# Attention as split fp32r products: query-heads and query split too, the normed tokens streamed from DRAM

## The chip, the cores and the metric

The kernel runs on one core of one Trainium2 chip. The metric is the device time of one execution in microseconds (us); lower is better. Engines are named as in the profile: PE is TensorE, DVE is VectorE, ACT is ScalarE, POOL is GpSimd and SP is SyncE, which here only issues DMAs.

## What is computed

Two layers of gated attention and feed-forward on 4 x 512 tokens of width 512. The change touches the first sublayer only, with everything in float32:

```python
q_hk  = (layernorm(x) @ Wq.T).reshape(B, S, H, K)           # 16 heads of 128
q_big = rope(einsum('bshk,hkq->bshq', q_hk, w_kc_q))        # 384 latent columns
q_r   = einsum('bshq,hqr->bhsr', q_big, W_qr)
k_r   = einsum('bld,hdr->bhlr', rope(ctx), W_kr)
attn  = softmax(einsum('bhsr,bhlr->bhsl', q_r, k_r))
ctx_c = einsum('bhsl,bld->bhsd', attn, rope(ctx))
x     = x + tanh(g) * (ctx_c folded with w_kc_kv and Wo)
```

Beside it two other parts run in the same phase: a top-153 search of a 512 x 512 affinity for the second layer, and the look-up of 4-bit-indexed feed-forward weights through one-hot products. The later sublayers (a SwiGLU, a mix, 64 experts) are not touched.

## The kernel before

**phase_prepare** (L144) normalizes x (DVE, L368), transposes 16 tiles of it on PE (L294) into banks 6 and 7 and evicts them on ACT (L326) into xT, 8 KB x 4 per partition, which stays in SBUF for the whole attention. Meanwhile it folds weights for 16 heads (w1 by L279 and L316, w2 by L282 and L318) and computes 16 tiles of affinities (L286, L323) into a buffer of two tiles. SP stores, batch after batch, four aff tiles (L236), then four heads of w1 and of w2 (L239, L240); ACT writes aff tile h only when the store of tile h-2 has landed.

**phase_attention** (L386) does 64 units, 16 heads x 4 batches, unit u = 4h + b. The order on each engine is written out by hand, in a loop over heads whose body has the four units; head 0 and head 15 stand outside the hardware loop. In body u PE does (L776 to L808): four transposes of attn of unit u-1 (turn, L737), the look-up (L748), context of u-1 (L755), **query** of u (L716), outputs 0 and 1 of u-1, scores 0 and 1 of u, **q_heads** of u+1 (L682), scores 2, the first two latent products of u+1, scores 3, and the last latents between outputs 2 and 3. q_heads and query are plain fp32 matmuls, 4 and 3 of them; latent, scores and output already are split products (L114): both operands are cut into a high part (rounded to fp32r) and a low part (the rest), and hi*hi + lo*hi + hi*lo are three fp32r matmuls.

The cutting is work of the other engines. ACT copies a high part, DVE or POOL subtracts it from the value: qp and q from PSUM (ACT L577, L581; DVE L899), ctx (ACT copies twice, L604 and L605, POOL subtracts, L547), wc and w2 once a head (ACT L634, POOL L543), from a common buffer part_raw that SP loads. ACT also evicts the transposes (L597) and the look-up (L612), and does the exps (L588), each after DVE's row maximum (L840); scores j waits for exp j-2, as the two score banks alternate. DVE does the rope products (L824, L834), which POOL adds into qrot (L510, L515), the residual adds (L850), the one-hot of the next unit (spread, L889) and the top-k in between. attn has two buffers, by b % 2.

SP's queue (L471 to L499) loads per head wq, wc, w1, w2, indices and affinities, and for each unit eight replications of index rows into idxr (L467, 132 KB each); a replication waits until the one-hot before it has been made from idxr. It is one in-order queue: whatever waits in it holds what follows.

Of the kernel before, what the change touches and what calls it, by code (L numbers as in the profile page):

```python
# [31 lines left out]
P = 128  # L32
# [111 lines left out]
def phase_prepare(nc, a, x_sb, xT, kvT, kv, ident, g):  # L144


    with ExitStack() as stack:
        sb, banks, sem = scoped(nc, stack)
        GROUP = HEADS // BATCH
        assert HEADS == TILES  # L150
        ctxT = sb("ctxT", [P, T])
# [24 lines left out]
        flat = xT[:, :, :].rearrange("p k t -> p (k t)")  # L176
# [31 lines left out]
        s_lut = sem("s_lut")  # L208
        s_idx0h = sem("s_idx0h")
# [3 lines left out]
        def _(sp):  # L213
# [31 lines left out]
            sp.wait_ge(s_fout, 32 * BATCH + 16)  # L245

# [13 lines left out]
        def _(pe):  # L260
# [10 lines left out]
            for n in range(BATCH):  # L271
# [17 lines left out]
                for t in range(n * SEQ_T, (n + 1) * SEQ_T):  # L289
                    pe.wait_ge(s_xn, t + 1)  # L290
                    if t >= 2:
                        pe.wait_ge(s_out, t - 1)
                    for k in range(KT):
                        tr = pe.transpose(ps[6 + t % 2][:, k * P:(k + 1) * P], xn[:, t % 4, k * P:(k + 1) * P],  # L294
                                          ident[:, :])
                    tr.then_inc(s_tr, 1)

        @block.scalar
        def _(act):
# [13 lines left out]
            for n in range(BATCH):  # L313
# [10 lines left out]
                for t in range(n * SEQ_T, (n + 1) * SEQ_T):  # L324
                    act.wait_ge(s_tr, t + 1)
                    act.activation(xT[:, :, t * P:(t + 1) * P],  # L326
                                   ps[6 + t % 2][:, :].rearrange("p (k c) -> p k c", k=KT), ACT.Copy)\
                        .then_inc(s_out, 1)

        @block.vector  # L330
        def _(dve):
# [24 lines left out]
            ch = Chain(dve, s_ch)  # L356
            for b in range(BATCH):
# [28 lines left out]
def phase_attention(nc, a, x_sb, xT, kvT, kv, ident, g):  # L386

    with ExitStack() as stack:
        sb, banks, sem = scoped(nc, stack)
        rot = sb("rot", [P, 2 * QT, SEQ])  # L390
        wq = sb("wq", [P, KT, HK])
        part_raw = sb("part_raw", [P, DIM])
        wc = sb("wc", [P, 2, 4 * P], F32R)
        w1 = sb("w1", [P, D_CQ])
# [3 lines left out]
        qrot = sb("qrot", [P, QT, SEQ])  # L398
        qp = sb("qp", [P, 2, SEQ], F32R)
        attn = sb("attn", [P, 2, SEQ_T, SEQ])  # L400
# [26 lines left out]
        names = """rot_in  # L427
            wq_in wc_in w1_in w2_in aff_in idx_in
# [5 lines left out]
            wc_hi wc_lo w2_hi w2_lo q_lo qp_lo ctx_lo""".split()  # L434
# [16 lines left out]
        def _(sp):  # L451
# [4 lines left out]
            wq_f = wq[:, :, :].rearrange("p k n -> p (k n)")  # L456

# [12 lines left out]
            def weights(h):  # L470

                need(sp, s["q_full"], h * 4)
                load(wq_f, a["wq"], h, "wq_in")
                need(sp, s["w2_hi"], h)
                need(sp, s["w2_lo"], h)
                load(part_raw[:, :], a["wc"], h, "wc_in")
                if isinstance(h, int) and h == 0:
                    sp.dma_start(rot[:, :, :], a["rot"]).then_inc(s["rot_in"], 16)
                replicate(h, 0)
                need(sp, s["qp_full"], h * 4)  # L480
                load(w1[:, :], a["w1"], h, "w1_in")
                replicate(h, 1)
                sp.wait_ge(s["wc_hi"], h + 1)
                sp.wait_ge(s["wc_lo"], h + 1)
                stand(sp)
                load(part_raw[:, :], a["w2"], h, "w2_in")

                if not (isinstance(h, int) and h == HEADS - 1):
                    need(sp, s["idx_cast"], h)
                    stand(sp)  # L490
                    load(idx[:, :], a["idx"], h + 1, "idx_in")
                need(sp, s["kept_made"], h)
                need(sp, s["tanh_done"], h)
                load(aff[:, :], a["aff"], h, "aff_in")
                for b in range(2, BATCH):
                    replicate(h, b)

            def body(h):
                weights(h)  # L499
# [4 lines left out]
        def _(pool):  # L504
            def ab_add(u):

                need(pool, s["qp_full"], u)
# [31 lines left out]
            def low_part(w, raw, name, h):  # L539

                pool.wait_ge(s[name + "_in"], h * 16 + 16)
                pool.wait_ge(s[name + "_hi"], h + 1)
                pool.tensor_tensor(w[:, 1, :], raw[:, :], w[:, 0, :], ALU.subtract).then_inc(s[name + "_lo"], 1)  # L543
# [5 lines left out]
            low_part(wc, part_raw, "wc", 0)  # L549
            ab_add(0)  # L550
            c_add(0)

            def body(h):
                for b in range(BATCH):
                    u = h * 4 + b
                    if b == 1:
                        low_part(w2, part_raw, "w2", h)
                    if b == 3 and not (isinstance(h, int) and h == HEADS - 1):
                        low_part(wc, part_raw, "wc", h + 1)
                    if b == 0 and not (isinstance(h, int) and h == HEADS - 1):  # L560
                        cast_indices(h)
                    lut_add(h, b)
                    if not (isinstance(h, int) and u == 0):
                        ctx_low(u - 1)
                    if not (isinstance(h, int) and u == UNITS - 1):
# [7 lines left out]
        def _(act):  # L573
# [9 lines left out]
            def exps(u, b, js):  # L583
                for j in js:
                    act.wait_ge(s["max_done"], u * 4 + j + 1)
                    if j == 0:
                        need(act, s["t_full"], u * 4 - 4)
                    act.activation(attn[:, b % 2, j, :], ps_s[j % 2][:, :], ACT.Exp, bias=nmax[:, b % 2, j:j + 1],  # L588
# [42 lines left out]
            def high_part(w, raw, name, h, last_read, n):  # L631
                act.wait_ge(s[name + "_in"], h * 16 + 16)
                need(act, s[last_read], n)
                act.activation(w[:, 0, :], raw[:, :], ACT.Copy).then_inc(s[name + "_hi"], 1)  # L634

            high_part(wc, part_raw, "wc", 0, "cc_full", 0)
            evac_q(0)

            def body(h):
                for b in range(BATCH):  # L640
                    u = h * 4 + b
                    first = isinstance(h, int) and u == 0
                    last = isinstance(h, int) and u == UNITS - 1
                    if b == 1:
                        high_part(w2, part_raw, "w2", h, "o_full", h * 16)
                    if b == 3 and not last:
                        high_part(wc, part_raw, "wc", h + 1, "cc_full", h * 8 + 8)
# [27 lines left out]
        def _(pe):  # L675
            def q_heads(u, b, h):

                if b == 0:
                    pe.wait_ge(s["wq_in"], h * 16 + 16)
                need(pe, s["qp_evac"], u)  # L680
                for k in range(KT):
                    mm = pe.matmul(ps_q[:, :], wq[:, k, :], xT[:, k, b * SEQ:(b + 1) * SEQ],  # L682
                                   start=(k == 0), stop=(k == KT - 1))
                mm.then_inc(s["q_full"], 1)

            def latent(u, b, h, which, rs=(0, 1)):

                if which == 0 and 0 in rs:
                    if b == 0:
                        pe.wait_ge(s["wc_hi"], h + 1)  # L690
                        pe.wait_ge(s["wc_lo"], h + 1)
# [14 lines left out]
            def query(u, b, h):  # L706

                if b == 0:
                    pe.wait_ge(s["w1_in"], h * 16 + 16)
                need(pe, s["o_add"], u * 4 - 4)  # L710
                for t in range(QT):
                    if t < 2:
                        pe.wait_ge(s["ab_add"], u * 2 + t + 1)
                    else:
                        pe.wait_ge(s["c_add"], u + 1)
                    mm = pe.matmul(ps_q[:, :], w1[:, t * P:(t + 1) * P], qrot[:, t, :],  # L716
                                   start=(t == 0), stop=(t == QT - 1))
# [10 lines left out]
            def turn(u, b, j):  # L728
# [7 lines left out]
                for l in range(SEQ_T):  # L736
                    tr = pe.transpose(ps_t[j % 3][:, l * P:(l + 1) * P], attn[:, b % 2, j, l * P:(l + 1) * P],  # L737
# [21 lines left out]
            def output(u, b, h, j):  # L759
                if j == 0:  # L760
                    if b == 0:
                        pe.wait_ge(s["w2_hi"], h + 1)
                        pe.wait_ge(s["w2_lo"], h + 1)
# [1025 lines left out]
def build(nc, a):  # L1789

    with ExitStack() as stack:
# [15 lines left out]
        with nc.sbuf_tensor("x_sb", [P, TILES, DIM], F32) as x_sb:  # L1807
            with nc.sbuf_tensor("xT", [P, KT, T], F32) as xT:
                with nc.sbuf_tensor("kvT", [P, 2, T], F32R) as kvT, nc.sbuf_tensor("kv", [P, TILES, D_C], F32) as kv:
                    phase_prepare(nc, a, x_sb, xT, kvT, kv, ident, g)  # L1810
                    phase_attention(nc, a, x_sb, xT, kvT, kv, ident, g)
# [81 lines left out]
```

## Time and profile before

| | us |
|---|---|
| median of 3 runs | 2710.62 (2707.54 to 2713.13) |
| the profiled execution | 2716.91 |
| its span, first to last instruction | 2714.7 |
| PE busy | 2516.6 (93%) |
| DVE busy | 2033.5 (75%) |
| ACT busy | 1152.9 (42%) |
| POOL busy | 1128.6 (42%) |

Busy shares are averages over phases with different limits: the attention phase runs from about 114 to 1578 us, and what its units cost is read from a unit, not from these shares. PE's own records are its matmuls; an fp32 matmul is two records, an fp32r matmul is one. The end of a matmul is modelled, so its rate is read from start to start. PEclk is the clock granted to PE as a share of 2.4 GHz. In a row of a timeline the bracket gives the idle time of the engine before it and what ended it.

### The profile page before, as it was taken

The page shows a single profiled execution, that of the slowest core. Times are in us where ns is not written, and L with a number is a line of the kernel's source. Part 1 is how long each engine was busy: PE and PEld are TensorE (multiplying, and loading weights), DVE is VectorE, ACT ScalarE, POOL GpSimd, SP SyncE. Part 2 cuts the span into 40 slices and gives each one's busy share as a digit, 9 for nine tenths or more (in the row PEclk, how much of TensorE's full clock was granted, in tenths as well). Part 3 has the DMA queues.
Part 4 walks back from the last instruction along what each step waited for, and adds up shares of the span by engine and source line. Part 5 has one row for each costly group of instructions (what it writes and reads, how often), then busy time and mean ns, then how long its engine had stood idle before and what let it go on. Part 6 is the DMA issues. An engine that isn't in the chain of part 4 may idle for free. (4 is left out here: it accounts for less than half of the span.)

```text
span 2714.7 us, 45373 instructions
## 1 busy us (share of the span) xinstructions
PE 2516.6 (93%) x14424; PEld 1823.3 (67%) x14424; DVE 2033.5 (75%) x3428; ACT 1152.9 (42%) x2091; POOL 1128.6 (42%) x1001
## 2 busy tenths in 40 slices
PE   3789999999999999999999979999965999999997
PEld 1346565556555555555556668877855999999997
DVE  4268888888888888888888834576557888888885
ACT  2433343333333333333334333333313666666664
POOL 0023333333333333333333334433514777777774
PEclk7889999999999999999999989999977999999999
DMA  8635443544344434443444140101106999999996
GB/s 262 210 62 103 91 68 73 92 87 83 62 88 86 90 60 83 86 90 60 83 94 87 21 173 0 47 0 46 47 31 215 265 271 268 267 268 269 267 268 119
DMA packets 151958, 335.61 MB, mean 124 GB/s; under 512 B 42640, under 2 KB 62480, under 8 KB 143120
## 3 DMA queue, kind: packets, MB, share of 16 engines
q1 hardware_dynamic: 81056, 242.82, 36.9%
q0 software_dynamic: 28672, 67.13, 11.1%
q10 hardware_dynamic: 42096, 24.25, 3.2%
q8 instruction: 40, 0.66, 0.1%
q14 instruction: 94, 0.77, 0.1%
HBM read 262.41 MB, written 71.70 MB: 123 GB/s over the span
## 5 line engine op out<-in xcount | busy, mean ns | idle before, releaser
L510 POOL TENSOR_TENSOR qrot<-prod 128x512 f32<-128x512 f32 x128 | 162.1, 1290 | 770.3 <-DVE prod L824 770.3
L588 ACT ACTIVATE attn<-ps_s,nmax 128x512 f32<-128x512 f32 x256 | 174.9, 685 | 375.9 <-DVE nmax L840 375.9
L1570 POOL DMA_INDIRECT out<-y_e,rows x128 | 223.8, 1748 | 88.9 <-issue 38.4
L682 PE MATMUL ps_q<-xT,wq 128*128 128x512 f32 x512 | 237.2, 607 | 9.2 <-DMA wq<-in_wq 9.2
L755 PE MATMUL ps_t<-attnT,kv 128*128 128x512 f32 x512 | 236.8, 605 | 0.7 <-ACT attnT L597 0.7
L870 DVE MAX8 top<-left 128x8 f32<-128x512 f32 x304 | 210.2, 691 | 19.8
L872 DVE MATCH_REPLACE8 left<-top,left 128x512 f32<-128x512 f32 x288 | 194.7, 676 | 0.0
L1559 POOL DMA_INDIRECT xg<-via_xn,rows x128 | 145.7, 1139 | 88.0 <-PE ps_xg L1613 48.3
L840 DVE TENSOR_REDUCE nmax<-ps_s 128x1 f32<-128x512 f32 x256 | 172.8, 684 | 9.0 <-PE ps_s L123 3.1
L716 PE MATMUL ps_q<-qrot,w 128*128 128x512 f32 x384 | 177.5, 599 | 0.0
L682 PEld LDWEIGHTS ps_q<-xT,wq 128*128 128x128 f32 x512 | 100.0, 196 | 111.2 <-issue 96.2
L824 DVE TENSOR_TENSOR prod<-ps_r,rot 128x512 f32<-128x512 f32 x256 | 164.2, 684 | 0.0
L119 PE MATMUL ps_s<-kvT,qp 128*128 128x512 f32 x256 | 132.6, 518 | 32.4 <-DVE qp L899 31.4
L597 ACT ACTIVATE attnT<-ps_t 128x512 f32<-128x512 f32 x256 | 132.1, 601 | 64.8 <-PE ps_t L737 63.9
L755 PEld LDWEIGHTS ps_t<-attnT,kv 128*128 128x128 f32 x512 | 92.0, 189 | 94.0 <-issue 91.8
L850 DVE SCALAR_TENSOR_TENSOR x_sb<-ps_t,rsum,x_sb 128x512 f32<-128x512 f32 x192 | 141.3, 736 | 11.6 <-issue 10.6
L119 PE MATMUL ps_tgu<-xgT,cut_g 128*128 128x256 f32 x512 | 145.4, 284 | 1.4 <-ACT xgT L1668 1.4
L123 PE MATMUL ps_tgu<-xgT,cut_g 128*128 128x256 f32 x512 | 145.2, 284 | 0.3 <-DVE xgT L1747 0.3
L120 PE MATMUL ps_tgu<-xgT,cut_g 128*128 128x256 f32 x512 | 144.6, 282 | 0.0
L119 PE MATMUL ps_tgu<-xgT,cut_u 128*128 128x256 f32 x512 | 143.9, 281 | 0.0
L120 PE MATMUL ps_tgu<-xgT,cut_u 128*128 128x256 f32 x512 | 143.9, 281 | 0.0
L123 PE MATMUL ps_tgu<-xgT,cut_u 128*128 128x256 f32 x512 | 143.6, 280 | 0.0
(233 smaller groups left out, 6869.7 us busy)
## 6 DMA issues: line engine op xcount, KB each, us to landing
idxr<-via_idxh SPq DMA_DIRECT2D x512, 132.0 KB, 5.2
raw_g<-in_w_gate SPq DMA_DIRECT2D x64, 512.0 KB, 6.1
raw_u<-in_w_up SPq DMA_DIRECT2D x64, 512.0 KB, 7.8
raw_d<-in_w_down SPq DMA_DIRECT2D x64, 512.0 KB, 5.7
idx<-in_idx SPq DMA_DIRECT2D x16, 528.0 KB, 7.4
via_lutgu<-w_gu ACTq DMA_DIRECT2D x16, 352.0 KB, 4.4
fold<-in_woT ACTq DMA_DIRECT2D x4, 1024.0 KB, 21.1
x_sb<-in_x SPq DMA_DIRECT2D x4, 1024.0 KB, 19.3
```

The source lines that it names most:

```text
L119: pe.matmul(out, a_hi, b_hi, start=start, stop=False)
L120: pe.matmul(out, a_lo, b_hi, start=False, stop=False)
L123: return pe.matmul(out, a_hi, b_lo, start=False, stop=stop)
L588: act.activation(attn[:, b % 2, j, :], ps_s[j % 2][:, :], ACT.Exp, bias=nmax[:, b % 2, j:j + 1], accum_out=esum[:, b % 2, j:j + 1]).then_i ...
L682: mm = pe.matmul(ps_q[:, :], wq[:, k, :], xT[:, k, b * SEQ:(b + 1) * SEQ], start=(k == 0), stop=(k == KT - 1))
L716: mm = pe.matmul(ps_q[:, :], w1[:, t * P:(t + 1) * P], qrot[:, t, :], start=(t == 0), stop=(t == QT - 1))
L755: mm = pe.matmul(ps_t[1][:, :], kv[:, b * SEQ_T + l, :], attnT[:, l, :], start=(l == 0), stop=(l == SEQ_T - 1))
L824: ins = dve.tensor_tensor(prod[:, t, :], ps_r[r][:, :], rot[:, tab, :], ALU.mult)
L840: dve.tensor_reduce(nmax[:, b % 2, j:j + 1], ps_s[j % 2][:, :], AX, ALU.max, negate=True)\
L870: dve.max(top8[:, :], src[:, :]).then_inc(s["topk"], 1)
L872: dve.match_replace(left[:, :], top8[:, :], src[:, :], LOWEST).then_inc(s["topk"], 1)
L1570: pool.indirect_dma_start(a["acc"][:, :], bass.IndirectOffsetOnAxis(ap=rows[:, qq, n:n + 1], axis=0), y[:, qq % 2, n, :], None, compute_op ...
```

## The change

- q_heads and query become split products: 12 fp32r matmuls for 4 fp32 ones, and 9 for 3. The weights wq and w1 are cut once a head (ACT high_part, POOL low_part), qrot once a unit in three tiles (ACT query_high, POOL query_low) into a new buffer qcut.
- The normed tokens are cut in the prepare phase: ACT's eviction writes the high part, a new DVE subtract the low part. They no longer stay in SBUF: each batch (2 MB) is stored to DRAM, and in the attention phase SP loads the 2 MB of a unit in four DMAs into the one buffer xs, once q_heads of the unit before has read it.
- Two raw buffers, a (wc, w2) and b (wq, w1), take the place of part_raw; SP's order of loads is written anew.
- attn has one buffer instead of two; exps of u wait for the transposes of u-1.
- On POOL ctx_low now stands ahead of the look-up's adds, and cast_indices moves from unit b=0 to b=1.

The core of the diff, engine by engine:

```diff
 # phase_prepare, SP, in the loop over batches n, after the aff stores
+                sp.wait_ge(s_out, (n + 1) * SEQ_T)
+                sp.wait_ge(s_xlo, (n + 1) * SEQ_T)
+                sp.dma_start(a["xs"][n], xs[:, n % 2, :, :, :].rearrange("p c k t -> p (c k t)").bitcast(F32))\
+                    .then_inc(s_xs, 16)
 # phase_prepare, PE, before the transposes of tile t >= 2
-                        pe.wait_ge(s_out, t - 1)
+                        pe.wait_ge(s_xlo, t - 1)
 # phase_prepare, DVE
+            def low_x(t):
+                dve.wait_ge(s_out, t + 1)
...
+                dve.tensor_tensor(xs[:, half, 1, :, part], ps[6 + t % 2][:, :].rearrange("p (k c) -> p k c", k=KT),
+                                  xs[:, half, 0, :, part], ALU.subtract).then_inc(s_xlo, 1)
...
+                    if t % SEQ_T > 0:
+                        low_x(t - 1)
+                low_x(b * SEQ_T + SEQ_T - 1)
 # phase_attention, SP
+            def tokens(u, b):
+                need(sp, s["q_full"], u)
+                for c in range(4):
+                    part = slice(c * 2 * SEQ, (c + 1) * 2 * SEQ)
+                    sp.dma_start(xs_flat[:, part], a["xs"][b][:, part])\
+                        .then_inc(s["xs_in"], 16)
+            load(raw["b"][:, :], a["wq"], 0, "b_in")
+            tokens(0, 0)
+            load(raw["a"][:, :], a["wc"], 0, "a_in")
+            sp.dma_start(rot[:, :, :], a["rot"]).then_inc(s["rot_in"], 16)
+            replicate(0, 0)
+            sp.wait_ge(s["b_lo"], 1)
+            load(raw["b"][:, 0:D_CQ], a["w1"], 0, "b_in")
+            load(aff[:, :], a["aff"], 0, "aff_in")
+            replicate(0, 1)
+            tokens(1, 1)
             def body(h):
+                for b in range(BATCH):
+                    if b == 0:
+                        sp.wait_ge(s["a_lo"], h * 2 + 1)
+                        load(raw["a"][:, :], a["w2"], h, "a_in")
...
+                    if b == 1 and more:
+                        sp.wait_ge(s["b_lo"], h * 2 + 2)
+                        load(raw["b"][:, :], a["wq"], h + 1, "b_in")
+                    if b == 2 and more:
+                        sp.wait_ge(s["a_lo"], h * 2 + 2)
+                        load(raw["a"][:, :], a["wc"], h + 1, "a_in")
+                    if b < 2 or more:
+                        replicate(h + (b + 2) // BATCH, (b + 2) % BATCH)
+                    if b == 3 and more:
+                        sp.wait_ge(s["b_lo"], h * 2 + 3)
+                        load(raw["b"][:, 0:D_CQ], a["w1"], h + 1, "b_in")
+                    if b < 2 or more:
+                        tokens(u + 2, (b + 2) % BATCH)
+                    if b == 3 and more:
+                        sp.wait_ge(s["kept_made"], h + 1)
...
+                        load(aff[:, :], a["aff"], h + 1, "aff_in")
 # phase_attention, POOL, unit u
                     if b == 1:
+                        low_part(w2, "a", h * 2 + 2)
+                    for t in range(QT):
+                        query_low(u, t)
+                    if not first:
+                        ctx_low(u - 1)
+                    if b == 3 and more:
+                        low_part(wq, "b", h * 2 + 3)
+                        low_part(wc, "a", h * 2 + 3)
+                        low_part(w1, "b", h * 2 + 4)
+                    if b == 1 and more:
                         cast_indices(h)
                     lut_add(h, b)
 # phase_attention, ACT, unit u
+                    if b == 3 and more:
+                        high_part(wq, "b", h * 2 + 3, "q_full", h * 4 + 4)
+                        high_part(wc, "a", h * 2 + 3, "cc_full", h * 8 + 8)
+                    query_high(u, 0)
                     if not first:
                         evac_back(u - 1)
+                    query_high(u, 1)
                     evac_lut(u)
+                    query_high(u, 2)
                     if not first:
                         evac_ctx(u - 1)
                     evac_qp(u)
+                    if b == 3 and more:
+                        high_part(w1, "b", h * 2 + 4, "qp_full", h * 4 + 4)
                     exps(u, b, (0, 1))
 # phase_attention, PE
             def q_heads(u, b, h):
                 if b == 0:
+                    pe.wait_ge(s["b_hi"], h * 2 + 1)
+                pe.wait_ge(s["xs_in"], u * 64 + 64)
...
+                for part, other in ((0, 0), (0, 1), (1, 0)):
+                    if part == 1 and b == 0:
+                        pe.wait_ge(s["b_lo"], h * 2 + 1)
+                    for k in range(KT):
+                        mm = pe.matmul(ps_q[:, :], wq[:, part, k * HK:(k + 1) * HK], xs[:, other, k, :],
...
             def query(u, b, h):
+                for part, other in ((0, 0), (1, 0), (0, 1)):
+                    for t in range(QT):
+                        if part == other == 0:
+                            pe.wait_ge(s["qr_hi"], u * QT + t + 1)
+                        if other == 1:
+                            pe.wait_ge(s["qr_lo"], u * QT + t + 1)
+                        mm = pe.matmul(ps_q[:, :], w1[:, part, t * P:(t + 1) * P], qcut[:, other, t, :],
...
```

high_part waits for the load's semaphore, then for the last reader of the old weights; low_part waits for high_part's. query_high waits for the rope add of its tile and for the query before.

## Rows read from the trace of the kernel before

**Rows 1.** Windows: stretch; us, busy PE, PEld, DVE, ACT, POOL (records), PEclk, DMA share, GB/s
```profile
800.00:1200.00 400.00, 390.89 (x1922) 236.96 (x1922) 334.06 (x594) 155.52 (x337) 132.22 (x139) 1.00 0.44 79
```
**Rows 2.** Timeline of all engines, one unit (b=3): start us, us, engine, line
```profile
833.74 2.09 PE L737 MATMUL ps_t<-ident,attn 128*128 128x128 f32 x16
...
840.10 2.74 PE L716 MATMUL ps_q<-qrot,w 128*128 128x512 f32 x6
...
840.14 1.31 DVE L889 TENSOR_SCALAR onehot<-idxr,g_which 128x4224 bf16<-128x4224 bf16 x1
...
840.79 0.59 ACT L605 ACTIVATE ctx<-ps_t 128x512 fp32r<-128x512 f32 x1
...
841.46 1.27 POOL L547 TENSOR_TENSOR ctx<-ctx_raw,ctx 128x512 fp32r<-128x512 f32 x1 [1.81 <-ACT ctx L605]
...
842.78 0.50 PE L119 MATMUL ps_t<-w,ctx 128*128 128x512 f32 x1
...
843.67 3.81 SPq L467 DMA_DIRECT2D idxr<-via_idxh  x8
...
845.83 3.59 PE L682 MATMUL ps_q<-xT,wq 128*128 128x512 f32 x8
846.23 0.69 ACT L588 ACTIVATE attn<-ps_s,nmax 128x512 f32<-128x512 f32 x1 [2.75 <-DVE nmax L840]
...
849.49 0.39 PE L120 MATMUL ps_s<-kvT,qp 128*128 128x512 f32 x1
...
850.17 0.69 DVE L899 TENSOR_TENSOR qT<-ps_q,qT 128x512 fp32r<-128x512 f32 x1
...
852.63 0.39 PE L119 MATMUL ps_t<-w,ctx 128*128 128x512 f32 x1
...
854.44 0.39 PE L123 MATMUL ps_q<-w,ctx 128*128 128x512 f32 x1
...
855.58 1.68 PE L737 MATMUL ps_t<-ident,attn 128*128 128x128 f32 x13
```
**Rows 3.** Groups of lines, PE: query's matmuls
```profile
L716 PE MATMUL ps_q<-qrot,w 128*128 128x512 f32 x384 | 177.5, 599 | 0.0
```
**Rows 4.** Timeline of DVE in another unit (b=1)
```profile
799.93 0.69 DVE L899 TENSOR_TENSOR qp<-ps_q,qp 128x512 fp32r<-128x512 f32 x1 [1.98 <-ACT qp L581]
...
806.58 0.69 DVE L899 TENSOR_TENSOR qT<-ps_q,qT 128x512 fp32r<-128x512 f32 x1 [0.48 <-ACT qT L577]
```
**Rows 5.** Timeline of all engines, 865 to 869, a unit b=0
```profile
865.99 1.31 DVE L889 TENSOR_SCALAR onehot<-idxr,g_which 128x4224 bf16<-128x4224 bf16 x1
...
867.52 1.35 SPq L467 DMA_DIRECT2D idxr<-via_idxh  x3
...
868.03 0.49 PE L119 MATMUL ps_s<-kvT,qp 128*128 128x512 f32 x1 [1.81 <-DVE qp L899]
```
**Rows 6.** DMA issues: KB each, median us from issue to landing
```profile
part_raw<-via_w SPq DMA_DIRECT2D x16, 256.0 KB, 6.6
...
w<-via_w SPq DMA_DIRECT2D x16, 192.0 KB, 2.9
```
**Rows 7.** Windows, as rows 1, after two idle times of PE
```profile
1999.97:2002.00 2.03, 2.03 (x5) 1.65 (x6) 0.00 (x0) 0.00 (x0) 0.00 (x0) 0.50 0.00 0
868.03:872.00 3.97, 3.97 (x12) 2.36 (x13) 3.87 (x8) 1.45 (x4) 0.00 (x0) 1.00 1.00 158
```
**Rows 8.** Timeline of PE in a later phase: the longer of those idle times
```profile
1999.97 0.79 PE L119 MATMUL ps_o<-dn,hcut 128*128 128x512 f32 x1 [6.13 <-DVE hcut L1446]
```
**Rows 9.** Timeline of SP's queue in the prepare phase and at its end
```profile
65.82 0.44 SPq L239 DMA_DIRECT2D via_w<-fold  x1
...
106.28 0.43 SPq L239 DMA_DIRECT2D via_w<-fold  x1
...
114.20 0.35 SPq L453 DMA_DIRECT2D wq<-in_wq  x1
```
**Rows 10.** Timeline of ACT in the prepare phase: an affinity tile written
```profile
75.53 0.60 ACT L323 ACTIVATE affo<-prep 128x512 f32<-128x512 f32 x1 [0.17 <-PE prep L286]
```

More of the change, by code:

```diff
@@ L390, in phase_attention @@
         rot = sb("rot", [P, 2 * QT, SEQ])
-        wq = sb("wq", [P, KT, HK])
-        part_raw = sb("part_raw", [P, DIM])
+        xs = sb("xs", [P, 2, KT, SEQ], F32R)
+        raw = {m: sb("raw_" + m, [P, DIM]) for m in "ab"}
+        wq = sb("wq", [P, 2, KT * HK], F32R)
         wc = sb("wc", [P, 2, 4 * P], F32R)
-        w1 = sb("w1", [P, D_CQ])
+        w1 = sb("w1", [P, 2, D_CQ], F32R)
         w2 = sb("w2", [P, 2, DIM], F32R)
@@ L398, in phase_attention @@
         qrot = sb("qrot", [P, QT, SEQ])
+        qcut = sb("qcut", [P, 2, QT, SEQ], F32R)
         qp = sb("qp", [P, 2, SEQ], F32R)
-        attn = sb("attn", [P, 2, SEQ_T, SEQ])
+        attn = sb("attn", [P, SEQ_T, SEQ])
         attnT = sb("attnT", [P, SEQ_T, SEQ])
@@ L468, in replicate @@
                         .then_inc(s["idx_rep"], 16)
[L470 to L496, printed above, removed]
@@ L537, in lut_add, with low_part, query_low @@
                                    lparts[:, GROUPS:, 0, :], ALU.add).then_inc(s["lut_added"], 1)
[L539 to L543, printed above, removed]
+            def low_part(w, m, n):
+                pool.wait_ge(s[m + "_hi"], n)
+                pool.tensor_tensor(w[:, 1, :], raw[m][:, 0:w.shape[2]], w[:, 0, :], ALU.subtract)\
+                    .then_inc(s[m + "_lo"], 1)
+            def query_low(u, t):
+                pool.wait_ge(s["qr_hi"], u * QT + t + 1)
+                need(pool, s["qp_full"], u)
+                pool.tensor_tensor(qcut[:, 1, t, :], qrot[:, t, :], qcut[:, 0, t, :], ALU.subtract)\
+                    .then_inc(s["qr_lo"], 1)
             def ctx_low(u):
@@ L555, in body @@
                     u = h * 4 + b
+                    first = isinstance(h, int) and u == 0
+                    last = isinstance(h, int) and u == UNITS - 1
+                    more = not (isinstance(h, int) and h == HEADS - 1)
                     if b == 1:
[L557 to L560, printed above, removed]
+                        low_part(w2, "a", h * 2 + 2)
[8 more added lines that the diff above has]
+                    if b == 1 and more:
                         cast_indices(h)
                     lut_add(h, b)
-                    if not (isinstance(h, int) and u == 0):
-                        ctx_low(u - 1)
-                    if not (isinstance(h, int) and u == UNITS - 1):
+                    if not last:
                         ab_add(u + 1)
@@ L629, in store, with high_part, query_high @@
                 act.dma_start(a["lutd"][:, :, bass.ds(h * D_COLS, D_COLS)], w_dn[:, :, :]).then_inc(s["w_out"], 16)
[L631 to L636, printed above, removed]
+            def high_part(w, m, n, last_read, times):
+                act.wait_ge(s[m + "_in"], n * 16)
+                need(act, s[last_read], times)
+                act.activation(w[:, 0, :], raw[m][:, 0:w.shape[2]], ACT.Copy).then_inc(s[m + "_hi"], 1)
+            def query_high(u, t):
+                if t < 2:
+                    act.wait_ge(s["ab_add"], u * 2 + t + 1)
+                else:
+                    act.wait_ge(s["c_add"], u + 1)
+                need(act, s["qp_full"], u)
+                act.activation(qcut[:, 0, t, :], qrot[:, t, :], ACT.Copy).then_inc(s["qr_hi"], 1)
+            high_part(wq, "b", 1, "q_full", 0)
+            high_part(wc, "a", 1, "cc_full", 0)
+            high_part(w1, "b", 2, "qp_full", 0)
             evac_q(0)
@@ L643, in body @@
                     last = isinstance(h, int) and u == UNITS - 1
+                    more = not (isinstance(h, int) and h == HEADS - 1)
                     if b == 1:
-                        high_part(w2, part_raw, "w2", h, "o_full", h * 16)
-                    if b == 3 and not last:
-                        high_part(wc, part_raw, "wc", h + 1, "cc_full", h * 8 + 8)
+                        high_part(w2, "a", h * 2 + 2, "o_full", h * 16)
+                    if b == 3 and more:
+                        high_part(wq, "b", h * 2 + 3, "q_full", h * 4 + 4)
+                        high_part(wc, "a", h * 2 + 3, "cc_full", h * 8 + 8)
+                    query_high(u, 0)
                     if not first:
                         evac_back(u - 1)
+                    query_high(u, 1)
                     evac_lut(u)
+                    query_high(u, 2)
                     if not first:
@@ L678, in q_heads @@
                 if b == 0:
[L679 to L683, printed above, removed]
+                    pe.wait_ge(s["b_hi"], h * 2 + 1)
+                pe.wait_ge(s["xs_in"], u * 64 + 64)
+                need(pe, s["qp_lo"], u)
+                for part, other in ((0, 0), (0, 1), (1, 0)):
[3 more added lines that the diff above has]
+                        mm = pe.matmul(ps_q[:, :], wq[:, part, k * HK:(k + 1) * HK], xs[:, other, k, :],
+                                       start=(part == other == k == 0), stop=(part == 1 and k == KT - 1))
                 mm.then_inc(s["q_full"], 1)
@@ L708, in query @@
                 if b == 0:
-                    pe.wait_ge(s["w1_in"], h * 16 + 16)
+                    pe.wait_ge(s["b_lo"], h * 2 + 2)
                 need(pe, s["o_add"], u * 4 - 4)
[L711 to L717, printed above, removed]
+                for part, other in ((0, 0), (1, 0), (0, 1)):
[5 more added lines that the diff above has]
+                        mm = pe.matmul(ps_q[:, :], w1[:, part, t * P:(t + 1) * P], qcut[:, other, t, :],
+                                       start=(part == other == t == 0), stop=(other == 1 and t == QT - 1))
                 mm.then_inc(s["qp_full"], 1)
@@ L736, in turn @@
                 for l in range(SEQ_T):
-                    tr = pe.transpose(ps_t[j % 3][:, l * P:(l + 1) * P], attn[:, b % 2, j, l * P:(l + 1) * P],
+                    tr = pe.transpose(ps_t[j % 3][:, l * P:(l + 1) * P], attn[:, j, l * P:(l + 1) * P],
                                       ident[:, :])
```

62 lines of the change are left out of this document (41 added, 21 removed).

## The prediction

> **What bounds the kernel now.** I read the windows first, then the groups of lines, then one unit in order of time, then the DMA issues. In the attention stretch TensorE is busy 390.9 of 400 us at a granted clock of 1.00 (its 2.4 GHz level), VectorE 334.1 [rows 1]. So TensorE's instruction order is the path and VectorE has about 3.5 us in hand in a unit of 21.8 us [rows 1, 2]. The change touches 64 such units and the prepare phase before them.
>
> I count x in us from a unit's first transpose, 833.74 [rows 2]: context ends and query starts at 840.10 (x 6.4), output 0 starts at 842.78 (x 9.0), q_heads runs from 845.83 (x 12.1) to 849.26 (x 15.5, one step before 849.49), the next unit starts at 855.58.
>
> **The products.** One fp32 matmul is two records: 384 records of query, 177.5 us, are 192 matmuls of 0.924 us [rows 3], 2.77 us a unit. q_heads' four take 3.43 us [rows 2]. An fp32r matmul of the same shape starts every 0.226 us (nine starts, 852.63 to 854.44, eight steps) [rows 2]. Three for one: query 9 x 0.226 = 2.04, q_heads 12 x 0.226 = 2.72. Saved 0.73 + 0.71 = 1.44 us a unit, 92 us in 64 units, if nothing else ends last.
>
> **Query's share is lost again.** Output 0 needs the low half of ctx. After context ScalarE copies twice (the second ends 841.38), then POOL subtracts from 841.46 to 842.73, and output 0 starts at 842.78 [rows 2], 2.7 us after context, just what query takes. A query of 2.04 us only makes TensorE wait there. So scores start at the same x, and only q_heads' 0.71 is left. VectorE lets most of it through: between its qp and qT subtractions it is busy 6.2 us and then idle 0.48 [rows 4]; qp's comes 0.7 earlier, but the maxes inside still wait for the scores. I take 0.6 us gained a unit.
>
> **POOL and ScalarE.** New in each unit are three copies (0.6 each, like the ctx copy) and three subtracts (1.27 each) [rows 2]. The first copy fits before the first transpose's eviction, the others between evictions; the subtracts fill x 3.1 to 6.9, done before context is copied: cover enough, worth nothing. In unit b=1 the low part of w2 (1.27) now stands ahead of them, so ctx's subtract starts at about 8.1 instead of 7.7: 0.45 us lost, leaving 0.15. If that cover went, each further POOL subtract would cost 1.27 a unit. One buffer for attn costs nothing: its readers, the transposes, precede the next exps by 12 us in TensorE's order.
>
> **The new wait: w1 in unit b=3.** high_part of w1 stands on ScalarE ahead of exps 0 and 1, and waits for w1's load. SP issues that load only after the eight index replications of the unit and after POOL's low part of wq (about x 10.8). Replication waits for the one-hot, which ends at 841.45 (x 7.7) [rows 2]; SP starts 0.22 us after it (867.30 to 867.52) [rows 5] and takes 3.81 us for eight [rows 2], so w1 is issued at x 12.0. A load in just this place, part_raw from via_w behind eight replications, lands in 6.6 us; alone, w1 took 2.9 [rows 6]. I take 6.3 (192 against 256 KB): x 18.3. The copy ends near 18.9, exp 0 (0.69) at 19.6, exp 1 at 20.3, then the eviction of q (0.6) at 20.9. Scores 2 wait for exp 0 and latent for q. VectorE's qT subtract came at x 16.4 (850.17 is the same place); now at 21.0: 4.6 us later, 15 times. Behind it on ScalarE stand exps, evac_q and store; POOL's low part of w1, lut_add and the rope adds wait too.
> TensorE then idles from x 14.8 to 19.6. After 6.13 us idle its granted clock is 0.50 (the 1.2 GHz level), after 1.81 it is 1.00 [rows 5, 7, 8]. 4.8 lies between; I take it as slow, 0.7 us more once scores and latents are stretched. So 5.3 x 15 = 80 us.
>
> **Token stream.** 2 MB a unit into one buffer: issued when q_heads ends (x 14.8) behind the replications, needed 18 us later. Present traffic is 79 GB/s at 0.44 share, so about 180 GB/s when busy [rows 1]; 1.7 MB a unit now plus 2.1 is 21 us at that rate, but the small index rows hold it down, and 2,056 KB of stores take under 8 us [rows 9]. I take 0, up to 1.5 us a unit. aff lands behind the tokens, while VectorE is late anyway in b=3.
>
> **Prepare.** 16 subtracts (0.69) [rows 4] enter between eviction and the next transpose but one: with two banks, four tiles take 1.7 us longer, four times, 7 us. Each batch adds a 2,048 KB store ahead of w1, w2 and the next aff stores on SP. At the end of the phase 2,056 KB take 7.9 us from issue (106.28) to SP's first load of the next phase (114.20) [rows 9], so a store adds 6. Now the w stores are issued at 65.82 and affo of the third head of the next batch is written at 75.53 [rows 9, 10], 2.8 us after they land near 72.7 (1,792 KB at the same rate). Now they start 4.4 later and carry 6 more, TensorE being 1.7 later: 4.4 + 6 - 2.8 - 1.7 = 5.9 us of waiting on the affo buffer, three times, 18 us. The last store adds 6. Sum 31. At the start of attention tokens 0 (6 us), w1 and three more products delay the first unit, but aff, which was awaited there, comes early: 2. Together 33; from 14 (no affo wait, no start cost) to 40.
>
> **Sum.** Units: 15 heads x (0.6 + 0.15 + 0.6) = 20, the last head 2: -22. w1 +80. Prepare and start +33. Total +91. The profiled execution, 2716.9 us (span 2714.7 and 2.2 around it), becomes 2808; the median shown, 2710.6, lies 6.3 below it, so I say **2802 us**. About 0.2%, 5.4 us, can be told from no change.
>
> **A rule beside it.** The one-hot (840.14 to 841.45) and ctx's subtract (841.46) follow each other here and never overlap [rows 2]. In b=1 POOL's third new subtract falls on x 6.9 to 8.1, across a one-hot at 6.4 to 7.7. The Trainium skill, "SBUF — State Buffer", "Who interferes with whom", says that VectorE's scalar operations in their two-port modes and GpSimd take a shared port in turns, the later one blocked for the whole instruction; by it POOL could start after the one-hot, and the sum would be rival D's. By the row alone nothing blocks, and I keep that.
>
> **Rivals.**
> A, faster: TensorE stays the bound. Place: ScalarE's w1 copy and output 0. It decides if w1 lands by x 12 and ctx's low part within 2.04 us of context. Then 92 is saved and 33 paid: -59, **2652**. For it: 98% busy [rows 1]. Against: POOL ends 0.05 us before output 0 already now [rows 2].
> B, a short wait: w1 lands in 2.9 us, not queued, at x 14.9; qT's subtract near 17.3, 0.9 late, 15 times, +14 for 80: +25, **2735**. For it: two loads, two landings [rows 6]; against: the replications are ahead.
> C, the stream binds: the 21 us above is the unit, 1.5 us more in 64: +96, **2898**. Against: large transfers run faster.
> D, POOL loses the one-hot's 1.31 us [rows 2] in each b=1 unit: 16 x 1.3 = 21, **2823**.
> That the change does not do what it says is no rival: the types alone fix three fp32r for one fp32.
>
> **How the numbers follow.** Forecast 0.64, A 0.05, B 0.15, C 0.08, D 0.08. The forecast's own bounds: prepare 14 to 40, units from -60 (VectorE lets all of q_heads and part of query through) to -10, the w1 wait from 50 (w1 lands 2 us sooner, clock kept) to 110 (clock low for the rest of the unit): 2735 to 2850, and 2755 to 2840 where they do not all go one way. Range 2730 to 2850 takes in B and D, leaves out A and C. A is faster; of B 0.02 falls within 0.2%, the rest is slower: 0.05, 0.02, 0.93.
>
> **What would show it.** Right: q_heads 2.7 us, query about 2 us with a gap up to 0.7 before output 0 put down to POOL's ctx; in each b=3 unit ScalarE idle some 9 us before the w1 copy, released by its DMA, and TensorE idle near 5 before scores 2; attention starting near 144 us instead of 114. Wrong: exps 0 and 1 of b=3 near x 12; waits on the token load; a unit under 20.6 us elsewhere.

## The result and the profile after

The changed kernel takes **2803.62 us** (median of 4 runs, 2802.86 to 2807.99); the kernel before takes 2711.34 beside it (4 runs, 2707.54 to 2713.13): 1.0346 times as long, 95% interval 1.0328 to 1.0364. The profiled execution after is 2802.86, with a span of 2801.1.

T(b) below is the time from the first PE transpose of a unit to that of the next, as an average over the heads (b=3 without the last head, which loads nothing more). "First" is the start of the first transpose of the attention phase.

| kernel | median us | first | T(0) | T(1) | T(2) | T(3) |
|---|---|---|---|---|---|---|
| before | 2711.3 | 165.8 | 23.67 | 21.74 | 21.74 | 21.84 |
| after | 2803.6 | 197.2 | 21.29 | 22.58 | 21.13 | 27.73 |
| difference, times units | | +31.4 | -36 | +13 | -10 | +88 |

The sum of the last row is 86, and the spans of the two profiled executions differ by 86.4 (2714.7 to 2801.1): nothing of weight happened outside the attention phase and the prepare phase. The median of before lies 6 below its profiled execution; that is the rest of the 92.

First the windows of the kernel after, for the stretch of [rows 1], with the same columns:

```profile
800.00:1200.00 400.00, 357.24 (x1938) 255.69 (x1937) 319.53 (x560) 175.60 (x379) 204.58 (x194) 0.97 0.69 169
```

TensorE, which was busy 390.9 of 400 us, now is 357.2: it does less and waits more. The traffic is twice that of before. The waits between 250 and 1550 us say for what (engine, line waited on, releaser: us in total, times, longest):

```profile
ACT w L696 <- DMA raw_b<-via_w: 129.6, 14, 9.4
...
PE ps_s L119 <- ACT attn L650: 68.9, 14, 5.1
...
DVE qT L981 <- ACT qT L639: 63.4, 14, 4.7
...
PE ps_t L119 <- POOL ctx L600: 32.6, 57, 0.8
...
PE ps_q L799 <- POOL qcut L595: 10.8, 14, 0.8
```

The first three come 14 times, once a head: the load of w1, and behind it on ScalarE the exps and the eviction of q. No wait on the token load stands among them. One such unit b=3 in order of time (start us, us, engine, line; it begins at 795.79, so x is the start less that):

```profile
798.82 3.74 POOL L595 TENSOR_TENSOR qcut<-qrot,qcut 128x512 fp32r<-128x512 f32 x3
...
802.27 2.64 PE L799 MATMUL ps_q<-qcut,w 128*128 128x512 f32 x9
...
803.89 3.85 SPq L490 DMA_DIRECT2D idxr<-via_idxh  x8
...
805.37 0.50 PE L119 MATMUL ps_t<-w,ctx 128*128 128x512 f32 x1 [0.46 <-POOL ctx L600]
...
808.05 0.35 SPq L478 DMA_DIRECT2D raw_b<-via_w  x1
808.23 2.88 PE L765 MATMUL ps_q<-xs,wq 128*128 128x512 f32 x12
811.14 1.77 SPq L499 DMA_DIRECT2D xs<-via_xs  x4
...
814.83 0.52 ACT L696 ACTIVATE w<-raw_b 128x384 fp32r<-128x384 f32 x1 [9.28 <-DMA raw_b<-via_w]
...
816.07 0.79 PE L119 MATMUL ps_s<-kvT,qp 128*128 128x512 f32 x1 [4.96 <-ACT attn L650]
817.21 0.69 DVE L981 TENSOR_TENSOR qT<-ps_q,qT 128x512 fp32r<-128x512 f32 x1 [4.56 <-ACT qT L639]
```

w1 is issued behind the eight replications at x 12.3, ScalarE stands 9.28 us in front of its copy, which starts at x 19.0, and qT's subtract comes at x 21.4 where it was at 16.4 [rows 2]. TensorE idles 4.96 and then runs at half clock (windows, columns as above: PEclk is the third from the end):

```profile
816.07:820.00 3.93, 3.93 (x9) 3.09 (x10) 2.25 (x4) 1.89 (x5) 1.82 (x4) 0.50 1.02 399
820.00:824.53 4.53, 4.53 (x16) 3.50 (x15) 3.26 (x7) 0.78 (x2) 1.57 (x2) 0.75 0.65 238
```

A unit b=1, POOL and then VectorE by their timelines:

```profile
942.66 1.26 POOL L588 TENSOR_TENSOR w<-raw_a,w 128x512 fp32r<-128x512 f32 x1
943.89 4.75 POOL L595 TENSOR_TENSOR qcut<-qrot,qcut 128x512 fp32r<-128x512 f32 x3
948.60 1.27 POOL L600 TENSOR_TENSOR ctx<-ctx_raw,ctx 128x512 fp32r<-128x512 f32 x1
```
```profile
946.02 1.49 DVE L971 TENSOR_SCALAR onehot<-idxr,g_which 128x4224 bf16<-128x4224 bf16 x1
```

Three subtracts take 4.75 us here and 3.74 in the b=3 unit above: the third starts at 946.36, beside the one-hot, and runs on past its end for 2.28 us in all.

In the prepare phase ScalarE now waits for an affinity buffer (the first such wait), and SP's queue reaches its first load of the attention phase at 145.47 where it was at 114.20 [rows 9]:

```profile
85.08 0.60 ACT L331 ACTIVATE affo<-prep 128x512 f32<-128x512 f32 x1 [4.52 <-DMA via_aff<-affo]
```
```profile
116.47 11.36 SPq L239 DMA_DIRECT2D via_aff<-affo  x4
132.79 0.33 SPq L242 DMA_DIRECT2D via_xs<-xs  x1
133.16 0.43 SPq L246 DMA_DIRECT2D via_w<-fold  x1
...
145.47 0.35 SPq L478 DMA_DIRECT2D raw_b<-in_wq  x1
```

Last, two things in the profile of before that the prediction did not use, each with its like after: a wait of VectorE at the turns of the loop, and queue 14, which carries instructions (packets, MB, share), both between 250 and 1500 us. Before:

```profile
DVE top L870 <- issue: 49.6, 13, 4.3
```
```profile
q14 instruction: 69, 0.57, 0.2%
```

After, VectorE has no such wait, and:

```profile
q14 instruction: 6, 0.05, 0.0%
```

### The profile page after: what moved, and what is told of

Its sections match the earlier page's. It is cut to its first block and busy times, and to the rows that moved or that the text cites. A ratio compares the mean times of both kernels' runs of the same rounds, so it can differ in the third digit from the quotient of the medians.

```text
span 2801.1 us, 48035 instructions
## 1 busy us (share of the span) xinstructions
PE 2467.6 (88%) x14872; PEld 1934.6 (69%) x14872; DVE 2061.3 (74%) x3444; ACT 1262.8 (45%) x2315; POOL 1412.3 (50%) x1225
## 5 line engine op out<-in xcount | busy, mean ns | idle before, releaser
L595 POOL TENSOR_TENSOR qcut<-qrot,qcut 128x512 fp32r<-128x512 f32 x192 | 255.5, 1360 | 0.0
L765 PE MATMUL ps_q<-xs,wq 128*128 128x512 f32 x768 | 189.2, 396 | 24.8 <-DMA xs<-via_xs 24.8
L765 PEld LDWEIGHTS ps_q<-xs,wq 128*128 128x128 f32 x768 | 147.2, 192 | 56.9 <-issue 24.3
L799 PE MATMUL ps_q<-qcut,w 128*128 128x512 f32 x576 | 174.8, 443 | 13.1 <-POOL qcut L595 11.7
L1641 POOL DMA_INDIRECT xg<-via_xn,rows x128 | 134.9, 1054 | 86.1 <-PE ps_xg L1695 50.4
L119 PE MATMUL ps_s<-kvT,qp 128*128 128x512 f32 x256 | 107.5, 420 | 76.0 <-ACT attn L650 74.5
L1323 POOL TENSOR_TENSOR dn<-ld,dn 128x512 fp32r<-128x512 f32 x44 | 59.8, 1360 | 202.4 <-ACT dn L1256 202.4
L799 PEld LDWEIGHTS ps_q<-qcut,w 128*128 128x128 f32 x576 | 109.3, 190 | 69.9 <-issue 30.1
L704 ACT ACTIVATE qcut<-qrot 128x512 fp32r<-128x512 f32 x192 | 124.6, 649 | 43.2 <-POOL qrot L556 42.9
```

The lines of the kernel that those rows point to most:

```text
L119: pe.matmul(out, a_hi, b_hi, start=start, stop=False)
L595: pool.tensor_tensor(qcut[:, 1, t, :], qrot[:, t, :], qcut[:, 0, t, :], ALU.subtract)\
L765: mm = pe.matmul(ps_q[:, :], wq[:, part, k * HK:(k + 1) * HK], xs[:, other, k, :], start=(part == other == k == 0), stop=(part == 1 and k ...
L799: mm = pe.matmul(ps_q[:, :], w1[:, part, t * P:(t + 1) * P], qcut[:, other, t, :], start=(part == other == t == 0), stop=(other == 1 and t ...
```

## The experiments

All kernels were timed beside the kernel before. T(b) of each, measured as above:

| kernel | median us | ratio, 95% | first | T(0) | T(1) | T(2) | T(3) |
|---|---|---|---|---|---|---|---|
| w2_low_cut | 2790.5 | 1.026 to 1.030 | 194.9 | 21.33 | 21.38 | 21.11 | 28.26 |
| onehot_cut_in_b1 | 2790.7 | 1.025 to 1.029 | 193.3 | 21.33 | 21.41 | 21.11 | 28.22 |
| xs_store_act_queue | 2786.2 | 1.024 to 1.028 | 181.7 | 21.28 | 22.67 | 21.12 | 27.80 |
| w1_separate_buffer | 2735.6 | 1.005 to 1.008 | 198.0 | 21.74 | 23.46 | 21.12 | 22.18 |
| w1_buffer_and_act_stores | 2723.9 | 1.002 to 1.004 | 180.0 | 21.71 | 23.55 | 21.12 | 22.18 |
| onehot_moved | 2689.1 | 0.988 to 0.992 | 185.9 | 21.22 | 21.25 | 21.25 | 22.18 |
| onehot_and_weight_copies_moved | 2676.9 | 0.984 to 0.988 | 181.8 | 21.25 | 21.24 | 21.23 | 21.68 |
| before_with_16_waits | 2689.3 | 0.988 to 0.993 | 168.6 | 21.75 | 21.75 | 21.74 | 21.83 |

**POOL in the units b=1.** Two kernels, each on the changed one: POOL's subtract of w2 made for 8 columns only, and the one-hot made for 8 columns only; the other columns are left out and keep old values.

```diff
-                        low_part(w2, "a", h * 2 + 2)
+                        low_part(w2, "a", h * 2 + 2, DIM if isinstance(h, int) and h == 0 else 8)
```

> The low part of w2 is made for 8 columns only from head 1 on (the rest stays that of head 0), so POOL is about 1.2 us shorter in unit b=1. If POOL's row of subtracts and the one-hot that runs across it make b=1 longer (22.6 us against 21.1 in b=2), b=1 falls to about 21.1 us and the time by 16 x 1.4 = 23 us to about 2781 us. If b=1 is long for another reason (the index load, the cast of the indices), b=1 stays above 22.3 us and the time within 5 us.

```diff
-                        spread(u + 1)
+                        spread(u + 1, 8 if b == 1 else BLOCKS * P)
```

> The changed kernel with the one-hot made in the units b=1 for 8 of its 4224 columns only (the other columns of it are left out, so those gathers read stale values); w2's low part stays whole. If VectorE's one-hot holds the port that POOL needs: every subtract of L595 takes 1.27 us, none 2.31, the units b=1 fall from 22.5 to about 21.4 and the kernel by 12 to 18, about 2788 us. If it is only the length of POOL's row (w2's subtract ahead of query_low): the units b=1 stay at 22.4 and the time within 3 us of 2803.

Both bring T(1) to 21.4, 1.2 below, and the kernel 13 us. The first alone could not tell the length of POOL's row from the one-hot; the second can, since w2's subtract stays whole in it (POOL, a unit b=1):

```profile
932.55 1.28 POOL L588 TENSOR_TENSOR w<-raw_a,w 128x512 fp32r<-128x512 f32 x1
933.79 3.76 POOL L595 TENSOR_TENSOR qcut<-qrot,qcut 128x512 fp32r<-128x512 f32 x3
937.51 1.27 POOL L600 TENSOR_TENSOR ctx<-ctx_raw,ctx 128x512 fp32r<-128x512 f32 x1
```

No subtract is long now. So w2's subtract costs next to nothing by its length (T(1) 21.41 with it, 21.38 without); it pushes the third subtract into the one-hot's time, and there that one stands still. The Trainium skill, "SBUF — State Buffer", "Who interferes with whom", says that of a VectorE instruction in a two-port mode and one of GpSimd the later is blocked for the whole instruction; these runs agree: in the unit of the changed kernel above the one-hot ends at 947.51 and the third subtract at 948.64, 1.1 us later, nearly the 1.27 that it takes alone, so that almost all of it ran only then. Of the 16 x 1.2 = 19 us, 13 arrive; the units b=3 give some back (27.73 to 28.2).

**The token stores of prepare** moved from SP's row to ScalarE's own queue:

```diff
-                sp.wait_ge(s_xlo, (n + 1) * SEQ_T)
-                sp.dma_start(a["xs"][n], xs[:, n % 2, :, :, :].rearrange("p c k t -> p (c k t)").bitcast(F32))\
-                    .then_inc(s_xs, 16)
+            def store_tokens(n):
+                act.wait_ge(s_xlo, (n + 1) * SEQ_T)
...
+                    if n > 0 and h == n * GROUP + 1:
+                        store_tokens(n - 1)
```

> The four token stores of the prepare phase are issued by ScalarE on its own queue, no longer ahead of the aff stores on SP's. If order on SP's queue makes the affo buffer wait (4.5, 3.4 and 4.2 us in the three batches), these waits fall below 1 us each and the time falls by about 10 us to 2793 us. If the bytes themselves set it, the waits stay above 3 us each and the time within 4 us.

17 us came back, more than the 10 expected: the first transpose comes 15.5 earlier. But the waits did not fall below 1 us each, as was expected: ScalarE's waits for an affinity buffer shrink from 4.52, 3.35 and 4.20 to 2.82, 1.11 and 3.99 us, 12.1 to 7.9 in all. SP's first load of the attention phase moves from 145.47 to 131.87: the last token store is issued at 123.95 instead of 132.79 (there SP had stood 5.0 us in front of it, its row of affinity stores ending at 127.83), and the load follows it after 7.9 instead of 12.7 us, now that the stores of w1 and w2 (119.08, before 133.16) go ahead of it and not behind. So the order on SP's row cost more than the waits for the affinity buffer.

**w1 in a buffer of its own**, loaded one unit earlier:

```diff
                     if b == 2 and more:
+                        sp.wait_ge(s["b_in"], (h * 2 + 3) * 16)
+                        load(raw["c"][:, :], a["w1"], h + 1, "b_in")
                         replicate(h + (b + 2) // BATCH, (b + 2) % BATCH)
-                    if b == 3 and more:
-                        sp.wait_ge(s["b_lo"], h * 2 + 3)
-                        load(raw["b"][:, 0:D_CQ], a["w1"], h + 1, "b_in")
```

> The changed kernel with a raw buffer of its own for w1, whose load is issued one unit earlier (unit b=2, ahead of the eight replications) instead of behind them in unit b=3. If w1's late load is what the units b=3 pay for: ScalarE's 9.28 us in front of the w1 copy goes, T(b=3) falls from 27.7 to the 21.3 of the units b=0 and b=2 of the same kernel, 15 x 6.4 = 96, about 2707 us. If the token stream is what bounds these units (192 KB more in an earlier unit beside the same stream): the wait returns in front of another load, the units b=3 stay above 24 and less than 50 us comes back, 2755 or more.

68 us came back by the medians, 59 by the spans of the profiled executions (2801.1, 2742.3), not 96. The wait is gone (ScalarE copies w1 right behind the eviction of qp, timeline of one unit b=3):

```profile
869.26 0.60 ACT L642 ACTIVATE qp<-ps_q 128x512 fp32r<-128x512 f32 x1 [1.00 <-PE ps_q L798]
869.76 0.52 ACT L695 ACTIVATE w<-raw_c 128x384 fp32r<-128x384 f32 x1
872.81 0.69 ACT L649 ACTIVATE attn<-ps_s,nmax 128x512 f32<-128x512 f32 x1 [2.53 <-DVE nmax L921]
```

and T(3) falls by 5.55, 83 us in 15 units. It stops at 22.2, not 21.3, and 21 are given back in the units b=1 (+0.88) and b=0 (+0.45). The token stream does not bind. The two set-backs are read below: b=0 under the one-hot, b=1 under the clock.

> The kernel above, and prepare's four token stores issued by ScalarE on its own queue. If the two costs are independent: 2707 less the 17 that the stores alone gave back, about 2690 us, faster than the kernel before by some 20. If the earlier start only lets the attention begin before its w1 and tokens have landed: 2700 to 2707, no gain on top.

12 more by the medians, 20 by the spans (2742.3, 2722.6), and the first transpose comes 18.0 earlier: within the spread of the four runs without it (2731 to 2744) the two parts add up. T(b) is as it was, so the earlier start lacks no load. The units b=1 of both take either 22.4 or 24.0 us: about 24.0 in 11 and 12 of the 16, where the changed kernel has 2; 9 units more at 1.6 us are the first kernel's +0.88. In both kinds PE waits for POOL 0.8 twice; what differs is the clock behind the waits, first a unit of 24.0 and then one of 22.4 (windows):

```profile
366.00:370.00 4.00, 4.00 (x13) 3.09 (x12) 2.33 (x4) 0.75 (x2) 1.45 (x3) 0.57 1.07 131
811.00:815.00 4.00, 4.00 (x20) 3.30 (x19) 3.53 (x7) 1.45 (x4) 1.68 (x4) 1.00 1.06 129
```

In the first, TensorE ran mostly at 1.2 GHz for 4 us, and 13 matmul records stand where the second has 20: 1.6 us on top of 0.8 + 0.8 of waiting. What decides between the two was not found.

**The one-hot moved** to where POOL is idle, and then ScalarE's copies of wq and wc behind the eviction of qp:

```diff
-        SHARES = ((0, 6), (6, 7), (7, 10)), ((10, 16), (16, 17), (17, 20)), \
+        SHARES = ((0, 8), (8, 9), (9, 10)), ((10, 18), (18, 19), (19, 20)), \
-                    if not last:
+                    if not last and b > 1:
                         spread(u + 1)
...
                     background(h, SHARES[b][2])
+                    if not last and b < 2:
+                        spread(u + 1)
```

> The kernel with a buffer of its own for w1 and the token stores on ScalarE's queue, and in its units b=0 and b=1 VectorE makes the one-hot six us later in its order (behind the second add of outputs, where POOL has nothing to do), two top-k steps taking its old place. If the units b=1 (23.55) and b=0 (21.7) pay for POOL's subtracts that stand still while the one-hot runs: L600's three subtracts take 3.8 us again, T(b=1) falls to about 21.4, T(b=0) to 21.3, 16 x 2.15 + 15 x 0.4 = 40 us, about 2684, faster than the kernel before. If the later one-hot makes the replications and tokens behind it on SP late, or delays qT's subtract: a new wait at L770 or L986, and 2710 or more.

Nearly as expected: T(1) 21.25, T(0) 21.22, 35 us less than the run above (40 expected). The one-hot now starts at x 14.3, where it was at 6.4 in b=1 and at 7.2 in b=0. There in b=0 it lay across ctx's subtract instead, which takes 1.62 us on average in the run above and 1.28 in this one; TensorE's wait for it ahead of output 0 falls from 0.93 to 0.59. POOL's new subtracts average 1276 ns here and 1360 there (groups of lines; this kernel):

```profile
L600 POOL TENSOR_TENSOR qcut<-qrot,qcut 128x512 fp32r<-128x512 f32 x192 | 239.4, 1276 | 0.0
```

> The kernel above, and in the units b=3 ScalarE makes the high parts of wq and wc just ahead of w1's instead of at the unit's start. If those two copies (0.63 us each) hold up the query's three splits there: T(b=3) falls from 22.2 to 21.2, 15 us, about 2669. If the units b=3 wait for something else: within 3 us of the run above; if POOL's low part of wq then comes too late for the third pass of the query heads: slower by up to 20.

12 us more, T(3) 21.68; half of what T(3) had above the other units was these copies, and the cause of the last 0.45 was not looked for. **This version beats both kernels**: 0.9857 of before, interval 0.984 to 0.988. Against a kernel before without VectorE's wait (the last run below, 0.9906 of before) some 12 us of that are left.

**VectorE at the loop's turn.** Three kernels put empty VectorE instructions ahead of the attention loop, on the guess that the place of the loop's code decides about the wait shown above.

> The kernel before with 20 empty instructions on VectorE ahead of its loop over heads, and nothing else. Before the change VectorE idled 3.8 us at 13 of the 14 turns of the loop with no releaser; after the change it does not. If that wait depends on where the loop's code lies, it goes or changes here, b=0 falls from 23.7 to about 21.8 us and the time by about 25 us to 2686 us. If it hangs on the affinity load that the first instruction of the loop needs, it stays and the time is 2708 to 2714 us.

> The kernel before with 64 empty VectorE instructions ahead of its attention loop, where the run above had 20. If the 4.3 us in which VectorE stands at 13 turns of the loop are its loop code being fetched again, and where the code lies decides it: the 69 instruction packets of queue 14 between 250 and 1500 us fall below 15, the wait of L870 on issue goes, T(b=0) falls from 23.7 to about 21.75, and the kernel gains 13 x 2.2 = 29 us, less some 4 for the empty instructions: about 2686 us. If the place of the code has nothing to do with it: the wait stays and the time is within 5 us of 2713.

> The kernel before with 100 empty VectorE instructions ahead of its attention loop (20 and 64 left the wait in place). If the place of the loop code decides, with a good stretch that neither 20 nor 64 reached: queue 14 falls from 69 packets to below 15 and T(b=0) to 21.75. If it does not decide: 69 packets and T(b=0) 23.7 again.

> The changed kernel with 64 empty VectorE instructions ahead of its attention loop. If the place of the loop code decides, some shift brings the wait into the changed kernel: 69 packets of queue 14, a wait of L952 on issue at the loop's turns and T(b=0) near 23.5, some 30 us slower. If the change freed VectorE's loop from fetching in another way: 6 packets, T(b=0) 21.3, the time 2803 to 2812.

The times were 2714.1, 2716.6, 2713.2 (one run) and 2795.5 (one run), with 69, 69, 69 and 6 packets of queue 14 and T(0) as without them. These runs decide nothing: the empty instructions are not in the built program, which has 185 VectorE instructions ahead of the loop with them and without. The traces count 6350 VectorE instructions in before and in the first three, 6366 in the changed kernel and in the last. They are repeats of the two kernels (the last, a single run, lies 7 below the lowest of the four of after). With waits that are already met, which do stay in the program:

```diff
+            for _ in range(32):
+                dve.wait_ge(s["q_evac"], 1)
             low_part(qT, ps_q, "q", 0)
```

> The kernel before with 32 waits that are already met ahead of VectorE's attention loop; they become 16 instructions of the program, as many as the change adds to VectorE ahead of this loop (its 16 subtracts of prepare), so that the loop's code lies where it lies in the changed kernel. The empty instructions of the earlier runs do not stand in the built program (185 VectorE instructions ahead of the loop with or without them), so they moved nothing. If the place of the code decides: queue 14 falls from 69 packets to about 6, L870's wait on issue goes, T(b=0) falls from 23.7 to 21.75, 13 x 2.2 = 29 us, about 2684. If it does not: 69 packets, T(b=0) 23.7, the time within 4 us of before.

2689.3, 25 us faster than before, with nothing else changed; its trace counts 6366 VectorE instructions. VectorE's waits in this stretch are on qp, qT and kept, and once 0.2 us on the index rows, none on issue, T(0) is 21.75 as in the other units, and:

```profile
q14 instruction: 5, 0.04, 0.0%
```

So in before VectorE stands at 13 loop turns because its loop code is fetched again (64 packets of some 8 KB less in 13 turns, about five a turn), and where the code lies decides it. The packets come at the time of the wait: at the turn where VectorE stands 3.91 us, until 861.21, queue 14 moves four between 855 and 865 us and none from there to 900. The Trainium skill, "Runtime: NRT & Kernel Launch", "Instruction fetch mechanics", says that a taken branch whose target isn't in the window of code at hand forces a fetch before execution goes on; the fetches and the wait, which come and go together here, agree.

## Why the prediction came out as it did, step by step

The total, 2802 for 2803.6, hides two steps that failed, with opposite signs: -36 for -9 in the units b=0, +13 for -2 in b=1. By the profiled spans the change is +86 for a forecast of +91; the forecast took 6.3 off for the median, while after's median lies 0.8 above its profiled execution (2802.9, for 2808). That the two totals meet within 2 us is in part luck. The bounds of the forecast also add up wrongly at the low end: 14 - 60 + 50 on 2710.6 is 2715, not 2735, so the range was narrower there than its own terms.

- **The w1 wait**: right in mechanism and place, a little small in size. Issue x 12.3 (12.0 forecast), copy x 19.0 (18.3), qT's subtract x 21.4 (21.0), TensorE idle 4.96 (4.8), clock 0.50 behind it. The forecast for these 15 units was +80, with nothing for the products; they came out at +88. qT's subtract is 5.0 later and not 4.6; from there to the unit's end it is 5.4 us before, about 6.3 on average after (7.3 in the unit shown), 0.9 more where 0.7 was put down to the clock. The run with w1 in its own buffer shows the cause: the wait goes and 83 us with it.
- **Query's share lost, q_heads' kept** (0.6 a unit): T(2), the units that neither the w1 wait nor a long subtract touches, fell from 21.74 to 21.13. In the unit b=0 that begins at 824.53 output 0 starts at x 9.1 (9.0 before), 0.45 of it a wait for ctx's low part. This step held; it was read from the profile, no run changed ctx's chain alone.
- **POOL in b=1** ("By the row alone nothing blocks, and I keep that") failed: forecast 0.15 gained, measured 0.84 lost a unit, 16 us in all. Rival D's mechanism, put at 0.08, did occur, at 1.2 us a unit where it said 1.3, beside the w1 wait and not in its place. In [rows 2] the two instructions follow each other, and that a row shows no overlap is no proof that overlap is free.
- **T(0)** failed the other way: forecast 0.6 gained, measured 2.4. The profile of before had the 49.6 us of VectorE's wait and the 69 packets in it; the prediction read T from b=3 and took all units for alike. The change puts 16 subtracts ahead of VectorE's loop, and 16 met waits in that place end the wait in before, with 5 packets where the changed kernel has 6. By that reading 15 x 1.9 = 29 us have nothing to do with the products; no run took the 16 out of the changed kernel. Against a kernel before without it (2689.3) the change costs 114 us, not 92.
- **Prepare and start**: +31.4 for +33, by other parts. The waits for the affinity buffer are 12.1 in all, not 17.7; from SP's first load to the first transpose it is 51.7 after as it was 51.6 before, not 2 more; the last store adds 4.8 from its issue to the load (12.7 for 7.9), not 6. SP's first load came 31.3 later, for 31. The 14.4 left over, put at 7 for the subtracts, hold the 5.0 that SP stands in front of the last token store, which the sum left out.
- **Rivals A, B and C** are out: w1 came at x 19; it landed 6.8 us after its issue (median), not 2.9, behind the replications; no unit waits for tokens, at 169 GB/s.

## What to carry to other kernels

A buffer shared by two loads fixes the order of those loads; if the second is issued late in a queue, the in-order engine that waits for it holds up all that stands behind it. Here one buffer of 192 KB gave back 68 of the 92 us (59 of 86 by the profiled spans), and a one-hot moved by seven to eight us another 35. Before units are taken for alike, time each kind of unit, the loop's turn among them. And make sure from the built program that an instruction put in to measure something is in it.

## What was not expected of the hardware

- 16 instructions ahead of a loop, which do nothing, took 25 us (0.9%) off a kernel of 2714 us; queue 14's packets fell from 69 to 5.
- A POOL subtract of 1.27 us takes 2.3 when VectorE's one-hot lies across it, and the one-hot itself 1.49 there for 1.31 [rows 2].
- Two waits of 0.8 us on TensorE were followed in some units by the 1.2 GHz level (granted clock 0.57 over 4 us) and in others not (1.00), in the same kernel and place: 24.0 or 22.4 us.
